# Expert blocks interleaved with the last routing steps, and weights split in early slots

### What does this kernel compute?

```python
def gnn(x, adj, W, a):                      # x: 16 x 512 x 128, 4 heads of 32
    h = (x @ W).reshape(B, N, H, HD).transpose(0, 2, 1, 3)
    e = leaky_relu(s1[:, :, :, None] + s2[:, :, None, :], 0.2)   # s1, s2: h times the halves of a
    e = where(adj[:, None] == 0, -inf, e)
    return softmax(e) @ h
def ffn(x, Wg, bg, W1, b1, W2, b2):         # 8 experts, hidden 512
    topk_scores, topk_idx = top_k(x @ Wg.T + bg, 2)
    combine = sum(softmax(topk_scores)[..., None] * one_hot(topk_idx, E), axis=-2)
    for e in range(E):
        y = relu(x @ W1[e].T + b1[e]) @ W2[e].T + b2[e]
        out = out + combine[..., e:e + 1] * y
x = x + gnn(layernorm(x), adj, W, a)
x = x + ffn(layernorm(x), Wg, bg, W1, b1, W2, b2)
```

### What was edited?

W1, b1 and W2 are loaded at the start; their maxima are taken in slots -1 and 1, the scales in slot 3, and the high and low halves in slots 3 to 11. After the routing of batch 11 a first table lists 41 full blocks of rows that are then in place; a second one, after batch 15, lists the rest, up to 71. The general slots end with slot 16 (17 on PE), and the routing of batches 13 to 15 is written out on each engine, with the steps of the first blocks between its parts. Blocks 0 to 15 use one PSUM bank each for transposed rows and results, where before two were used in turn, and several tiles share memory with others.

```diff
-SCALE1, SCALE2 = 12, 17
+EARLY = 12
+FULL = -(-(2 * N * EARLY - E * (BLK - 1)) // BLK)
+SHARED = 16
+        def XTp(B):
+            return XTb[1 if B.n < SHARED else B.p]
+        def Yp(B):
+            return Yb[1 if B.n < SHARED else B.p]
...
         # sync
             load_adj(Batch(0))
+            sp.dma_start(W1r, W1.rearrange("d e h -> d (e h)")).then_inc(S["ld_w1"], 16)
             sp.dma_start(xr[:, 4 * NT:TILES, :], xd[:, 4 * NT:TILES, :]).then_inc(S["ld_x2"], 16)
             load_adj(Batch(1))
...
+            sp.dma_start(W2r, W2.rearrange("p e c d -> p (e c d)")).then_inc(S["ld_w2"], 16)
...
             sp.wait_ge(S["tab_ready"], 1)
-            sp.wait_ge(S["pads_ready"], 16 * (E + 1))
+            sp.wait_ge(S["o_ready"], (NB - 1) * NT)
             for k in range(4):
-                sp.wait_ge(scattered[k], 16 * 2 * NT * NB // 4)
+                sp.wait_ge(scattered[k], 16 * 2 * NT * EARLY // 4)
...
-            blocks(sp, load_rows)
+            for n in range(BLOCKS):
+                if n == FULL:
+                    sp.wait_ge(S["tab_ready"], 2)
+                    sp.wait_ge(S["pads_ready"], 16 * (E + 1))
+                    for k in range(4):
+                        sp.wait_ge(scattered[k], 16 * 2 * NT * NB // 4)
+                load_rows(Batch(n))
+                if n == 10:
+                    pad_rows(sp, range(E // 2))
...
         # gpsimd, b13 to b15 are the last batches
-            slots(pool, body, 0, 4)
+            slots(pool, body, 0, NB + 1)
-            blocks(pool, send)
+            scatter(b13, 0)
+            rstd2(b15)
+            scatter(b13, 1)
+            scatter(b13, 2)
+            scatter(b13, 3)
+            scatter(b14, 0)
+            send(Batch(0))
+            scatter(b14, 1)
+            send(Batch(1))
+            scatter(b14, 2)
+            scatter(b14, 3)
+            send(Batch(2))
+            scatter(b15, 0)
+            send(Batch(3))
+            scatter(b15, 1)
+            scatter(b15, 2)
+            send(Batch(4))
+            scatter(b15, 3)
+            for n in range(5, BLOCKS):
+                send(Batch(n))
...
         # scalar, in the slots and behind them
-                if at.s == NB + 1:
-                    high_weights(W1r, W1f, sc[:, 3:4], SCALE1)
+                if 3 <= at.s < 3 + PIECES:
+                    high_weights(W1r, W1f, sc[:, 3:4], at.s - 3)
+                    high_weights(W2r, W2f, sc[:, 7:8], at.s - 3)
...
+            hidden(step(-3))
+            hidden(step(-2))
+            normalised2(b15)
+            hidden(step(-1))
+            weights(b14)
+            copy_x2T(b15)
+            hidden(step(0))
+            high_rows(b15)
+            hidden(step(1))
+            hidden(step(2))
+            weights(b15)
+            for n in range(3, BLOCKS):
+                hidden(step(n))
+                if n == 6:
+                    pad_rows(act, range(E // 2, E))
...
         # vector, new functions (did: one instruction and a wait for it)
+            def counts(row):
+                dve.wait_ge(S["place_steps"], (EARLY if row == 0 else NB) * PLACE_STEPS)
+                did(dve.tensor_tensor(cnt[:, row, :], carry[:, :], C(C_BASE), ALU.subtract))
+            def table1():
+                whole(1, 0, 0)
+                prefix(1)
+                did(dve.tensor_scalar(cnt[:, 5, :], cnt[:, 1, :], -float(BLK), float(CAP), ALU.mult, ALU.add))
+                passed(0, FULL, 4)
+                starts(0, FULL, 5, None)
...
         # vector, in the slots
+                if at.s == 3:
+                    scales()
...
+                    dve.wait_ge(S["ld_w1"], 16)
+                    largest_weights(W1r, 0)
...
-                if at.s == NB - 1:
-                    dve.wait_ge(S["ld_w1"], 32)
-                    largest_weights(W1r, 0)
+                if at.s == 1:
+                    dve.wait_ge(S["ld_w2"], 32)
                     largest_weights(b1r[:, :], 2)
...
+                    largest_weights(W2r, 1)
+                if 4 <= at.s < 4 + PIECES:
+                    low_weights(W1r, W1f, sc[:, 3:4], at.s - 4, 2 * (at.s - 4) + 1)
+                if 4 + PIECES <= at.s < 4 + 2 * PIECES:
+                    low_weights(W2r, W2f, sc[:, 7:8], at.s - 4 - PIECES, 2 * (at.s - 4 - PIECES) + 2)
+                if at.s == EARLY + 3:
+                    counts(0)
+                if at.s == EARLY + 4:
+                    table1()
+                    done_blocks()
+            slots(dve, body, 1, NB + 1)
...
         # vector, behind the slots (the parts of routing of b13 to b15 as before, in this order)
+            low_rows(b14)
+            for k in range(8):
+                route(b14, k)
+            shift2(b15)
+            work(step(-2))
+            for k in range(8, ROUTE_STEPS):
+                route(b14, k)
+            difference(b14)
+            work(step(-1))
+            positions(b14)
+            chosen(b14)
+            places(b14)
+            work(step(0))
+            for k in range(4):
+                route(b15, k)
+            low_rows(b15)
+            for k in range(4, 8):
+                route(b15, k)
+            work(step(1))
+            for k in range(8, ROUTE_STEPS):
+                route(b15, k)
+            difference(b15)
+            work(step(2))
+            positions(b15)
+            chosen(b15)
+            places(b15)
+            counts(9)
...
+            work(step(3))
+            table2a()
+            work(step(4))
+            table2b()
+            work(step(5))
+            table2c()
...
         # tensor, behind the slots
+            transpose_rows2(b14)
             pe.wait_ge(S["tab_ready"], 1)
-            steps(pe, layers)
+            layers(step(-3))
+            gate_after(b14)
+            layers(step(-2))
+            layers(step(-1))
+            ranks_after(b14)
...
+            transpose_rows2(b15)
+            layers(step(0))
+            gate_after(b15)
+            layers(step(1))
+            layers(step(2))
+            ranks_after(b15)
+            for n in range(3, BLOCKS):
+                layers(step(n))
```

More of the change, by code:

```diff
@@ L149 @@
 TAIL = NB - 2
-SCALE1, SCALE2 = 12, 17
+EARLY = 12
+FULL = -(-(2 * N * EARLY - E * (BLK - 1)) // BLK)
+SHARED = 16
+SCALES = 17
 PIECES = 4
@@ L328, in build, with slots @@
         yd = ybuf.rearrange("(t p k) d -> p t k d", k=2, p=P)
-        def slots(eng, body, ahead, behind):
-            for s in range(-ahead, NB + behind):
+        def slots(eng, body, ahead, end):
+            for s in range(-ahead, end):
                 at = lambda k, s=s: Batch(s + k) if 0 <= s + k < NB else None
@@ L341, in blocks, with step @@
                 body(Batch(n))
-        def steps(eng, body):
-            for s in range(-3, BLOCKS):
-                body(lambda k, s=s: Batch(s + k) if 0 <= s + k < BLOCKS else None)
+        def step(n):
+            return lambda k: Batch(n + k) if 0 <= n + k < BLOCKS else None
         def pad_rows(eng, experts):
@@ L516, in _, with high_weights @@
                                   a[h:h + 1, lo:lo + HD].rearrange("h d -> d h")).then_inc(S["ld_small"], 16)
-            def high_weights(raw, split, scale, step):
-                act.wait_ge(S["scale_steps"], step)
+            def high_weights(raw, split, scale, k):
+                act.wait_ge(S["scale_steps"], SCALES)
                 w = E * HID // PIECES
-                for k in range(PIECES):
-                    act.activation(split[:, 0, k * w:(k + 1) * w], raw[:, k * w:(k + 1) * w], ACT.Copy,
-                                   scale=scale).then_inc(S["w_act"], 1)
+                act.activation(split[:, 0, k * w:(k + 1) * w], raw[:, k * w:(k + 1) * w], ACT.Copy,
+                               scale=scale).then_inc(S["w_act"], 1)
             def sign(M, k):
@@ L613, in body @@
                     normalised2(m2)
-                if at.s == NB + 1:
-                    high_weights(W1r, W1f, sc[:, 3:4], SCALE1)
-            slots(act, body, 1, 4)
-            high_weights(W2r, W2f, sc[:, 7:8], SCALE2)
+                if 3 <= at.s < 3 + PIECES:
+                    high_weights(W1r, W1f, sc[:, 3:4], at.s - 3)
+                    high_weights(W2r, W2f, sc[:, 7:8], at.s - 3)
+            slots(act, body, 1, NB + 1)
             def hidden(at):
@@ L623, in hidden @@
                     ge(act, S["up_ready"], (X.n - 1) * NC)
-                    act.activation(xt[:, X.p], XTp[X.p], ACT.Copy).then_inc(S["xt_ready"], 1)
+                    if X.n == 0:
+                        act.wait_ge(S["w_dve"], 2 * PIECES)
+                    act.activation(xt[:, X.p], XTp(X), ACT.Copy).then_inc(S["xt_ready"], 1)
                 if U:
                     ge(act, S["split_steps"], (U.n - 1) * 2)
+                    if U.n == 0:
+                        act.wait_ge(S["tab_ready"], 1)
+                    if U.n == FULL:
+                        act.wait_ge(S["tab_ready"], 2)
```

(175 more changed lines are left out.)

73 lines of the change are left out of this document (31 added, 42 removed).

### What does the profiler show before the change?

The page is one execution under the profiler, slowest core; times in us unless marked ns, Lnnn a source line. Parts: engine busy times, 40 slices in busy tenths (PEclk is TensorE's granted clock), DMA queues, the critical chain, the costliest instruction groups (busy, mean ns, idle before and its releaser), DMA issues.

```text
span 643.7 us, 22405 instructions
## 1 busy us (share of the span) xinstructions
PE 487.8 (76%) x7509; PEld 441.4 (69%) x7509; DVE 528.5 (82%) x1550; ACT 449.0 (70%) x908; POOL 434.8 (68%) x384
## 2 busy tenths in 40 slices
PE   0788997788988888887752059999999999999000
PEld 0578896677977888777651048888888888888000
DVE  3489899899999999999885848877888887888197
ACT  1588886767878888888114248888888888886164
POOL 2344358888888888888676616787877877778400
PEclk9999988899889889999675569999999999999655
DMA  8732112222133232201041422322232333231399
GB/s 304 289 93 95 51 41 88 88 92 86 46 97 101 92 97 96 97 31 36 31 169 41 110 58 81 91 85 86 86 95 85 86 89 89 89 88 55 93 371 320
DMA packets 60780, 67.92 MB, mean 106 GB/s; under 512 B 7266, under 2 KB 46317, under 8 KB 60416
## 3 DMA queue, kind: packets, MB, share of 16 engines
q1 hardware_dynamic: 41936, 44.31, 22.3%
q0 software_dynamic: 8816, 17.46, 7.7%
q10 hardware_dynamic: 9920, 4.73, 2.8%
HBM read 44.16 MB, written 23.22 MB: 105 GB/s over the span
## 4 chain that ended last, share of the span: by engine, by line
issue 32%; DVE 30%; POOL 17%; PE 8%; DMA 7%; ACT 4%; POOLq 1%; ACTq 1%; DVEq 0%; SPq 0%
POOL expert_out L502 12%; DVE edge L767 5%; POOL expert_rows L452 3%; DVE G L775 3%; DVE bs L661 3%; PE bank L1210 2%; PE bank L1201 2%; DVE T L784 2%; DMA adji<-expert_out 2%; DVE mv L664 2%; DVE s L846 1%; DVE OH L925 1%; DMA G<-expert_out 1%; DMA out<-G 1%; DMA acol<-in_L_gnn_a 1%
## 5 line engine op out<-in xcount | busy, mean ns | idle before, releaser
L502 POOL DMA_INDIRECT expert_out<-ysb,bidx x142 | 171.0, 1204 | 61.5 <-issue 43.2
L452 POOL DMA_INDIRECT expert_rows<-rowt,idx x128 | 150.3, 1174 | 43.6 <-issue 31.5
L534 ACT ACTIVATE G<-bank,s2c 128x512 uint8<-128x512 f32 x256 | 153.8, 703 | 1.2 <-PE bank L1210 1.2
L631 ACT ACTIVATE h<-bank,b1s,sc 128x256 f32<-128x256 f32 x284 | 137.4, 564 | 12.8 <-PE bank L1378 12.4
L1210 PE MATMUL bank<-V,G 128*128 128x66 bf16 x3072 | 136.1, 202 | 0.0
L1210 PEld LDWEIGHTS bank<-V,G 128*128 128x128 fp8e4 x3072 | 126.1, 103 | 9.3 <-issue 2.4
L1390 PEld LDWEIGHTS bank<-W2h,G 128*128 128x128 f16 x1704 | 96.3, 97 | 19.2 <-issue 19.1
L1390 PE MATMUL bank<-W2h,G 128*128 x1704 | 106.3, 219 | 3.4 <-DVE ysb L1136 1.4
L1378 PE MATMUL bank<-xt,W1h 128*128 128x256 f16 x852 | 105.9, 275 | 0.0
L1121 DVE TENSOR_TENSOR G<-h,G 128x1024 f16<-128x1024 f32 x71 | 87.0, 1226 | 2.4
L1378 PEld LDWEIGHTS bank<-xt,W1h 128*128 x852 | 80.9, 99 | 8.8 <-issue 0.2
(11 more groups left out here) (158 smaller groups left out, 766.5 us busy)
## 6 DMA issues: line engine op xcount, KB each, us to landing
adji<-in_adj SPq DMA_DIRECT2D x16, 1024.0 KB, 5.5
xb<-expert_rows SPq DMA_DIRECT2D x71, 130.0 KB
G<-in_L_ffn_W SPq DMA_DIRECT2D x2, 2048.0 KB, 9.0
adji<-expert_out SPq DMA_DIRECT2D x8, 512.0 KB, 5.6
G<-expert_out SPq DMA_DIRECT2D x8, 512.0 KB, 7.7
expert_out<-ysb,bidx POOLq DMA_INDIRECT x142
expert_rows<-rowt,idx POOLq DMA_INDIRECT x128
out<-adji ACTq DMA_DIRECT2D x8, 256.0 KB, 7.0
```

What stands on the lines that cost most here:

```text
L452: pool.indirect_dma_start(xs, bass.IndirectOffsetOnAxis(ap=idx[:, Z.q, k, j:j + 1], axis=0), rowt[:, Z.q, j, :], None).then_inc(scattered[ ...
L502: pool.indirect_dma_start(ybuf, bass.IndirectOffsetOnAxis(ap=bidx[:, B.o, t:t + 1], axis=0), ysb[:, B.q, t, :], None, bounds_check=2 * TOK ...
L534: act.activation(Gs[:, M.p, h // 2, mt, :, h % 2], zb[h][:, :], ACT.Sign, bias=s2c[:, M.p, mt, h:h + 1]).then_inc(S["z_used"], 1)
L631: act.activation(h32[:, U.p, c, :], Up[U.p][c // 2][:, (c % 2) * BLK:(c % 2 + 1) * BLK], ACT.Relu, bias=b1s[:, bass.ds(ex * NC + c, 1)], s ...
```

### How long did it take before?

| | |
|---|---|
| time, median of 3 runs | 643.46 us (643.13 to 643.54) |
| the profiled execution's own time | 645.63 us |
| its span in the trace | 643.7 us |
| busy share of the span | PE 76%, DVE 82%, ACT 70%, POOL 68% |
| attention and routing slots | to about 335 us |
| first block's rows in place | 376.96 us |
| sends of block results (POOL, L502) | 142, first at 390.39 us |
| load of the results for the combine | 605.86 us |

### Did it help?

Change in run time: -1.4%.

The changed kernel takes 633.63 us, median of 10 runs (630.37 to 637.72), beside 642.91 us for the kernel before (10 runs): a ratio of 0.9862, 95% interval 0.9835 to 0.9889, or 8.9 us less by my estimate from the ratio. The profiled execution took 638.77 us, 5.1 us above that median, and its span is 636.9 us, so the two traces differ by 6.8 us only.

What follows compares the result with a forecast made beforehand. The prediction took POOL's scatters and sends to bound the end: 24 us of gaps filled, less 15 us delay of batch 13 and 3 us of waits, made 6 us won, 637.5 us, range 628 to 647.

Steps and rivals of the forecast that it cites:

- POOL's empty time before the first send: POOL after batch 13's first scatter: empty 3.07, 18.30 and some 2.5 us; sends of early blocks win at most 24 us.
- The weights and the first table on VectorE: VectorE's slots: weights 17 us, less about 5, plus about 6 for the table, 18; 3 absorbed, batch 13 15 us later.
- the gap at the start: VectorE's wait of 4.63 us at 21.98, which the maximum of W1 was to fit.
- The end hangs on POOL: Expert stage: POOL issues 142 row sends, one every 1.51 us; after the last only the untouched combine is left.
- 3.02 us as POOL's own price of two sends: Expert stage: a send every 1.51 us on POOL, so 3.02 us for a block of two.
- Counting POOL's gaps: POOL from batch 13's first scatter on: 24 us of gaps, less 15 delay and 3 new waits, 6 us won.
- Waits behind the interleaving and single buffers: POOL behind batch 13: scatters waiting behind sends, and single buffers in the first 16 blocks, together 3 us.

### Why the prediction held, and where its picture was wrong

The change makes the kernel 8.9 us faster (633.63 us, ratio 0.9862), and the main cause is shown. With the weights moved into the slots but the blocks left behind the routing, the kernel took 647.64 us, 4.2 us more than before by the ratio. So moving the weights costs, and starting the blocks on full lists of the first twelve batches, while routing still runs, is worth 13 to 14 us. The forecast was 637.5 us, with a range of 628 to 647 that holds the measured time.

- **POOL's empty time before the first send, about 24 us, can be filled: held.** In the changed kernel POOL waits 1.11 and 1.88 us in that stretch, where it had waited 3.07 and 18.30. From batch 13's first scatter to the last send it needs 250.6 us instead of 269.7, 19.1 less; 24 less 3 for new waits had made 21.
- **The weights and the first table on VectorE delay batch 13 by 15 us: near.** Its first scatter came 12.25 us later. The slots lost 13.8 us by the last of them. With the weights moved and no first table they lost 13.5, but the scatter came only 8.85 later, since the maximum of W1 (4.4 us) no longer stands in the last slots. The first table took 5.9 us (333.95 to 339.83), of which some 3 reached the scatter. The maximum of W1 did fit the gap at the start: it ran from 17.65 to 22.07, and the next step started at 21.99, as before (21.98). With VectorE's work on the weights cut to a few columns the kernel took 627.43 us, 6.2 us less, so the delay is paid at the end. The last slot of that run came 10.5 us earlier; whether 6 or 10 us of it are paid, the spread of the executions leaves open.
- **"The end hangs on POOL", 3.02 us for a block of two sends: right for the very end, wrong for the pace of the blocks.** With one send instead of two POOL stood idle for 77 of 140 us, and a block still took 3.04 us; with one of three matrix products left out on TensorE it took 2.69 us, and the kernel 616.12 us. So TensorE sets that pace. What does hang on POOL is its queue: its last send starts 8.0 us after VectorE has begun to copy the last block's results, and with half the sends 1.8 us after it, 6.2 us less, where the kernel gained 8.3 us (625.3 us).
- **3.02 us as POOL's own price of two sends: wrong, since a send has no fixed price.** In the changed kernel one took from 0.98 to 1.71 us. With half the sends POOL had nothing else to do, and still one took 1.36 us on average in the steady blocks: 55 of the 71 ended 0.81 to 0.83 us after the start of a subtraction on VectorE that began during them, and the 10 that met none took 0.98 to 1.00 us. That subtraction comes once for a block, at TensorE's pace, which is a likely reason that POOL's two sends fill the same 3.04 us without a gap. This is read from traces; no run took the subtraction away. The Trainium skill, DMA: Bandwidth & Descriptors, section SWDGE vs HWDGE vs iDMA, says that GpSimd writes the descriptors of its DMAs into rings in SBUF, and that VectorE locks it out of there during its two-port modes. The trace agrees with it as far as VectorE holds up a send; that this subtraction of two tensors runs in such a mode, no run here shows.
- **Counting POOL's gaps gave the size of the gain all the same: in part luck.** In the traces the 19.1 us less 12.25 are the 6.8 us by which the last send came earlier, where the forecast had 6. The luck is that the 3.02 us a block, which the forecast put down to the sends, was TensorE's pace, and that the change left this pace as it was (3.04 us before and after). But POOL is nearly as full as TensorE: putting 16 scatter DMAs from the routing stretch among later blocks made the kernel 9.3 us slower (642.95 us), so what POOL does not do in the routing stretch it has to do later. That is a likely reason why its gaps measured the gain, though they don't pace the blocks.
- **Waits behind the interleaving and single buffers, 3 us: right for POOL's own waits, far too little for the blocks.** Block 0 is done 28.1 us earlier, block 20 only 9.5 us: the first twenty take 78.4 us instead of 59.8, which gives back 18.5. With half the sends they still took 74.8 us, so POOL's queue explains 3.6 us of it, and with the last scatters put later 73.7. Of the other 14.9 us the trace with half the sends puts 8.8 in the first six blocks, which run between routing and table steps, and 6.1 in blocks 6 to 15. There VectorE has no more routing, and TensorE waits for copies out of the one PSUM bank that blocks 0 to 15 share; from block 16 on, with two banks, the loss is gone. No run gave these blocks a second bank, so that this is worth 6 us is an estimate.

Open is why executions of the changed kernel spread over 7.4 us (630.37 to 637.72), more than the kernel before (5.1).

### What carries over to other kernels?

An engine that issues without a gap need not set the pace: take work from it and from its rival, and see whose absence shortens the period. When early work is pulled into a latency-bound stretch, follow one instruction per block through the trace: block 0 came 28.1 us earlier, block 20 only 9.5 and the last one 8.2, and the kernel gained 8.9. And work moved out of a tail into slots whose engine is full is not free; here it cost 4.2 us by itself and paid only since it came with the early blocks.

### What did the hardware show that was not expected?

Indirect DMAs on POOL have no fixed price. The 142 sends took 1.21 us each beside blocks of 3.04 us, and 1.09 us beside blocks of 2.69 us; with half of them left out, one took 1.36 us on average in the steady blocks. Where a subtraction on VectorE began during a send, the send mostly ended 0.82 us after that start. And two engines can look full at once, POOL without a gap and TensorE busy for 19.8 of 20 us, while only TensorE's work, when cut, shortened the steady block.
